# Bias products over all 128 rows, plain final scatters and a new order of the attention steps in a two-FFN-and-attention kernel

## The edit

- The bias products of both FFNs and of the weight preparation use all 128 contraction rows; the rows past 24 are zero. The selector's load grows from 48 to 256 KB.
- The inversion: the tile table is one comparison instead of a comparison and a product, and the token number goes into the row table as a second scalar of the same instruction. The index is copied before the owners are reduced.
- The final output is put together in SBUF (VectorE adds normalised row times deviation to what ScalarE wrote as product times coefficient plus mean) and scattered plainly. The initial store of x to the output and the adding DMA are gone. A payload row grows from 130 to 133 words.
- The attention's constants are loaded before the first FFN's tiles instead of among them.
- ScalarE normalises all four blocks of an attention step; before, VectorE did two of them.
- The inversions of denominators, the rotations of k and the spreads take other places in the order of the attention; the start of both FFNs' tiles and the tables of the second are reordered too.

```diff
@@ -24,7 +24,8 @@
 EPS = 1e-5
 WSCALE = 64.0
 BPARTS = 3 * EXPERTS
-PAY = D + 2
+IDX, COEF, MEAN, STD = D + 1, D + 2, D + 3, D + 4
...
@@ -91,10 +92,10 @@
     h[:, H_ONES:H_ONES + P] = 1
     h[:, H_IOTA:H_IOTA + P] = np.arange(P)
     h[:, H_NEGID:H_NEGID + P] = -np.eye(P)
-    sel = np.zeros((BPARTS, EXPERTS, P), np.float16)
+    sel = np.zeros((P, EXPERTS, P), np.float16)
     for e in range(EXPERTS):
-        sel[:, e, 0] = WSCALE * (expert[:BPARTS] == e)
-    return f, h, sel.reshape(BPARTS, EXPERTS * P)
+        sel[0:BPARTS, e, P - 1] = WSCALE * (expert[:BPARTS] == e)
+    return f, h, sel.reshape(P, EXPERTS * P)
 
...
-        std = [sb(f"std{u}", [P, n]) for u, (_, n) in enumerate(UNITS)]
+        mv = [sb(f"mv{u}", [P, n, 2]) for u, (_, n) in enumerate(UNITS[:U_F1])]
+        std = [sb(f"std{u}", [P, n]) for u, (_, n) in enumerate(UNITS[:U_F1])]
         rstd = sb("rstd0", [P, NB]), sb("rstda", [P, NB]), sb("rstd1", [P, NB])
         shift = sb("shift0", [P, NB]), sb("shifta", [P, NB]), sb("shift1", [P, NB])
...
+        std += [pay[:, t0:t0 + n, STD] for t0, n in UNITS[U_F1:]]
         xrT = sb("xrT", [P, 4, STEP])
...
+            sp.dma_start(lepe_b[:], lepe_in).then_inc(attn_loaded, 16)
+            sp.dma_start(taps[:], taps_in.to_broadcast([P, TAPS, P])).then_inc(attn_loaded, 16)
...
-                if n == RW:
-                    sp.dma_start(cf[:, C_MASK:], cf_in[:, C_MASK:]).then_inc(attn_loaded, 16)
-                    sp.dma_start(wattn[:], wattn_in).then_inc(attn_loaded, 16)
-                    sp.dma_start(lepe_b[:], lepe_in).then_inc(attn_loaded, 16)
-                    sp.dma_start(taps[:], taps_in.to_broadcast([P, TAPS, P])).then_inc(attn_loaded, 16)
...
@@ -338,10 +339,6 @@
             sp.dma_start(rows1[PADBASE:ROWS1, :].rearrange("(b p k) w -> p b (k w)", p=P, k=PADROWS),
                          flat[:, None, :].to_broadcast([P, 2, PADROWS * PAY])).then_inc(cleared, 16)
 
-            for a in range(4):
-                sp.wait_ge(x_updated, a + 1)
-                sp.dma_start(out[a * STEP:(a + 1) * STEP, :].rearrange("(t p) d -> p t d", p=P), x[:, 4 * a:4 * a + 4, :]
-                             ).then_inc(out_set, 16)
             sp.wait_ge(tables_ready, 2)
             for i in range(EARLY):
                 load_weights(NT + i)
@@ -355,9 +352,8 @@
                 if i == FIXED:
                     sp.wait_ge(fixed_ready, 1)
                 load_rows(NT + i)
-            sp.wait_ge(out_set, 64)
             for s in range(RY):
-                sp.wait_ge(added[s], 16 * len(range(s, NT, RY)))
...
+            nc.gpsimd.memset(bias[:], 0.0).then_inc(bias_cleared, 1)
...
-                    out=ringX[:, n % RX, 0:D], out_offset=None, in_=rows0,
+                    out=ringX[:, n % RX, 1:D + 1], out_offset=None, in_=rows0,
...
-            pool.wait_ge(out_set, 64)
             for i in range(NT):
                 n = NT + i
-                pool.wait_ge(y_copied, n + 1)
+                pool.wait_ge(y_summed, i + 1)
                 nc.gpsimd.indirect_dma_start(
-                    out=out, out_offset=bass.IndirectOffsetOnAxis(ap=ringX[:, n % RX, D:D + 1].bitcast(U32), axis=0),
-                    in_=ybuf[:, i % RY, :], in_offset=None, bounds_check=TOKENS - 1, oob_is_err=False,
-                    compute_op=ALU.add).then_inc(added[i % RY], 16)
+                    out=out, out_offset=bass.IndirectOffsetOnAxis(ap=ringX[:, n % RX, IDX:IDX + 1].bitcast(U32), axis=0),
+                    in_=ybuf[:, i % RY, :], in_offset=None, bounds_check=TOKENS - 1, oob_is_err=False).then_inc(placed[i % RY], 16)
...
                             sc.wait_ge(y_stored[q], 16 * 4)
-                    nc.scalar.activation(ybuf[:, i % RY, :], bank[3 + n % 2][:, 0:D], ACT.Copy,
-                                         scale=ringX[:, n % RX, D + 1:D + 2]).then_inc(y_copied, 1)
+                    nc.scalar.activation(ybuf[:, i % RY, :], bank[3 + n % 2][:, 0:D], ACT.Identity,
+                                         scale=ringX[:, n % RX, COEF:COEF + 1], bias=ringX[:, n % RX, MEAN:MEAN + 1]).then_inc(y_copied, 1)
...
 
                 if a == 0:
                     sc.wait_ge(rows0_written, 64)
-                normalize(U_ATT + a, 1, (4 * a + 2, 4 * a + 3), lambda t: xn[:, t, :]).then_inc(att_xn[1], 1)
+                normalize(U_ATT + a, 1, range(4 * a, 4 * a + 4), lambda t: xn[:, t, :]).then_inc(att_xn, 1)
...
             sc.dma_start(cf[:, C_BASIS:C_MASK], cf_in[:, C_BASIS:C_MASK]).then_inc(basis_loaded, 16)
-            sc.dma_start(sel16[0:BPARTS, :], sel_in).then_inc(basis_loaded, 16)
+            sc.dma_start(sel16[:], sel_in).then_inc(basis_loaded, 16)
...
@@ -623,28 +618,30 @@
             means(1)
             for a in range(2):
                 if a:
+                    spread(a)
                     deviations(U_ATT + a + 2)
-                values(a + 1)
-                spread(a)
-                if a == 0:
+                    values(a + 1)
+                else:
+                    values(a + 1)
+                    spread(a)
                     deviations(U_ATT + a + 2)
                 normalize_attention(a + 2)
                 norm_attention(a + 2)
                 gates(a + 1)
                 means(a + 2)
+            spread(2)
             raw_copy(4, 0, 5)
             deviations(U_F1)
             raw_copy(5, 1, 5)
             values(3)
-            spread(2)
             nc.scalar.activation(spare[:, 3:4], eps[:], ACT.Exp)
             payload(0)
             probability(1, 0, 8, ld1)
             gates(3)
             nc.scalar.activation(spare[:, 4:5], eps[:], ACT.Sqrt)
-            deviations(U_F1 + 1)
             spread(3)
             raw_copy(6, 2, 5)
+            deviations(U_F1 + 1)
...
                 tile3 = [P, NB, NT]
-                link(nc.vector.tensor_tensor(intilef[:], cf[:, None, C_TILE:C_TILE + NT].to_broadcast(tile3),
-                                             posqf[:, :, None].to_broadcast(tile3), ALU.is_equal))
-                nc.vector.tensor_tensor(intile[:], intilef[:], cf[:, C_TOKEN:C_TOKEN + NB, None].to_broadcast(tile3), ALU.mult)
+                nc.vector.tensor_tensor(intile[:], cf[:, None, C_TILE:C_TILE + NT].to_broadcast(tile3),
+                                        posq[:, :, None].to_broadcast(tile3), ALU.is_equal)
                 for t in range(NB):
-                    nc.vector.tensor_scalar(inrow[:, t, :], iota16, pospf[:, t:t + 1], None, ALU.is_equal).then_inc(inrow_ready, 1)
+                    nc.vector.tensor_scalar(inrow[:, t, :], iota16, pospf[:, t:t + 1], cf[:, C_TOKEN + t:C_TOKEN + t + 1],
+                                            ALU.is_equal, ALU.mult).then_inc(inrow_ready, 1)
 
             def owners0():
 
                 tile3 = [P, NT, 2 * EXPERTS]
                 link(nc.vector.tensor_tensor(over[:], cum[:].rearrange("p l e -> p (l e)")[:, None, :].to_broadcast(tile3),
...
                 nc.vector.tensor_copy(idx[:], bank[5][:, 3 * P:3 * P + NT]).then_inc(idx_ready, 1)
+                link(nc.vector.tensor_reduce(owner[:], over[:], X, ALU.add))
                 link(nc.vector.tensor_scalar(owner8[:], owner[:], float(EXPERTS), -float(EXPERTS), ALU.is_ge, ALU.mult))
                 link(nc.vector.tensor_tensor(owner[:], owner[:], owner8[:], ALU.add))
                 nc.vector.tensor_scalar(isrow[:, 0:NT], owner[:], float(EXPERTS - 1), cf[:, C_PART + 2:C_PART + 3], ALU.min, ALU.is_equal)
...
+            def owners1(i0, count):
 
                 tile3 = [P, count, EXPERTS]
-                o, r = over1[:, 0:count, :], rowf[:, 0:count]
+                o = over1[:, 0:count, :]
                 n = NT + i0
                 nc.vector.tensor_tensor(jump[:, 0:EXPERTS - 1], offset[:, 1:EXPERTS], offset[:, 0:EXPERTS - 1], ALU.subtract)
...
                 link(nc.vector.tensor_tensor(have[:], run[:], base, ALU.subtract))
                 link(nc.vector.tensor_copy(icnt[:], have[:]))
                 link(nc.vector.tensor_scalar(iwhole[:], icnt[:], -P, None, ALU.bitwise_and))
                 link(nc.vector.tensor_tensor(left[:], iwhole[:], early[:], ALU.subtract))
+
+            def late_offsets():
+
                 link(nc.vector.tensor_tensor_scan(cum1[:], ones1[:, 0:EXPERTS], left[:], 0.0, ALU.mult, ALU.add))
                 link(nc.vector.tensor_tensor(first1[:], cum1[:], left[:], ALU.subtract))
                 link(nc.vector.tensor_tensor(offset[:], base, first1[:], ALU.subtract))
                 link(nc.vector.tensor_tensor(offset[:], offset[:], early[:], ALU.add))
+
+            def late_owners():
+
+                owners1(EARLY, MID)
+
+            def late_rows():
+
                 rows_from(EARLY, MID, early[:, 0:1])
-                fixed_rows()
 
             def bias_rest(part, out):
 
...
+            def add_rows(i):
+
+                n = NT + i
+                v.wait_ge(y_copied, n + 1)
```

(110 more changed lines are left out.)

19 lines of the change are left out of this document (8 added, 11 removed).

## The program it belongs to

```python
def ffn(x):                                   # x: [tokens, 128], already normalised
    probs = softmax(x @ Wr + br)              # 8 experts
    e = argmax(probs)                         # one expert for each token
    h = gelu(x @ W1[e] + b1[e])               # 512
    return (h @ W2[e] + b2[e]) * max(probs)

def attn(x):                                  # sequences of 256, 8 heads of 16
    q, k, v, g = x @ Wq.T, x @ Wk.T, x @ Wv.T, x @ Wg.T
    q, k = rope(q), rope(k)
    num = q @ (k.T @ v) * s + sum(v)
    den = q @ sum(k) * s + seq_len
    return ((num / den + conv5(v) + b) * g) @ Wo.T

x = x + 0.5 * ffn(layernorm(x))
x = x + attn(layernorm(x))
x = x + 0.5 * ffn(layernorm(x))
```

## Baseline

| what | us |
|---|---|
| median of three runs | 225.44 (223.99 to 225.64) |
| profiled execution, its own time | 220.87 |
| profiled execution, span | 219.0 |
| TensorE matmuls busy in the span | 189.3 (86%) |
| VectorE busy | 121.2 (55%) |
| ScalarE busy | 105.7 (48%) |
| GpSimd busy | 100.6 (46%) |

### Its profile

How to read it: one execution, slowest core, us unless ns; L and a number is a source line. 1 busy time by engine, 2 the same in 40 slices (tenths; PEclk the granted TensorE clock), 3 DMA queues, 4 the chain that set the end, 5 groups by cost and what they waited for, 6 DMA issues and landing times.

```text
span 219.0 us, 4784 instructions
## 1 busy us (share of the span) xinstructions
PE 189.3 (86%) x1566; PEld 146.2 (67%) x1566; DVE 121.2 (55%) x460; ACT 105.7 (48%) x260; POOL 100.6 (46%) x128
## 2 busy tenths in 40 slices
PE   7999959989999987999989998559569999999900
PEld 3743338979999975656858675444358999999800
DVE  0977944332334379789988679687583543111000
ACT  3646755444554775322234653946323655555400
POOL 5091077775611754710000005762533687777860
PEclk9988988999999999999999969965976999999985
DMA  6999043996763531149999301235312355422220
GB/s 168 365 393 312 5 162 119 306 363 181 159 244 132 183 85 48 51 149 386 382 380 377 108 0 40 81 98 215 88 35 52 40 72 73 58 48 39 18 19 0
DMA packets 26864, 33.03 MB, mean 151 GB/s; under 512 B 3512, under 2 KB 17976, under 8 KB 26840
## 3 DMA queue, kind: packets, MB, share of 16 engines
q1 hardware_dynamic: 18192, 26.05, 34.0%
q0 software_dynamic: 5072, 4.68, 12.0%
q10 hardware_dynamic: 3576, 2.00, 3.4%
HBM read 11.13 MB, written 15.23 MB: 120 GB/s over the span
## 4 chain that ended last, share of the span: by engine, by line
PE 60%; DVE 12%; DMA 11%; POOL 5%; issue 4%; ACT 2%; SPq 2%; POOLq 1%; DVEq 0%
PE bank L1162 18%; PE bank L1149 4%; PE bank L1120 4%; PE bank L1150 4%; PE bank L1151 4%; POOL w1f L402 3%; DMA ring<-table 3%; PE bank L1100 3%; PE bank L1160 3%; DMA ringX<-rows 2%; PE bank L1137 2%; PE bank L1227 2%; PE bank L1229 2%; PE bank L1228 2%; DMA x<-x_in 2%
## 5 line engine op out<-in xcount | busy, mean ns | idle before, releaser
L1162 PE MATMUL bank<-ring,act 128*128 128x128 f32 x304 | 45.3, 293 | 0.0
L428 POOL DMA_INDIRECT out<-ybuf,ringX x23 | 36.1, 1571 | 16.2 <-issue 8.2
L1162 PEld LDWEIGHTS bank<-ring,act 128*128 128x128 f32 x304 | 37.8, 195 | 2.6
L854 DVE TENSOR_TENSOR xl<-bank,xh 128x128 f16<-128x128 f32 x46 | 13.4, 291 | 45.8 <-ACT xh L468 45.7
L421 POOL DMA_INDIRECT rows<-pay,pos x16 | 15.7, 981 | 50.1 <-DVE pos L786 39.3
L474 ACT ACTIVATE act<-bank 128x512 f32<-128x512 f32 x46 | 27.5, 597 | 15.4 <-PE bank L1151 12.1
L395 POOL DMA_INDIRECT ringX<-rows,idx x23 | 22.5, 979 | 20.0 <-DVE idx L771 10.2
L1149 PE MATMUL bank<-xh,ring 128*128 128x128 f16 x152 | 29.4, 228 | 2.0 <-issue 1.2
L1150 PE MATMUL bank<-xl,ring 128*128 128x128 f16 x152 | 29.3, 228 | 0.0
L1151 PE MATMUL bank<-xh,ring 128*128 128x128 f16 x152 | 29.2, 228 | 0.0
L468 ACT CAST xh<-bank 128x128 f16<-128x128 f32 x46 | 12.2, 266 | 33.8 <-PE bank L1137 33.8
(11 more groups left out here) (228 smaller groups left out, 400.7 us busy)
## 6 DMA issues: line engine op xcount, KB each, us to landing
rows<-padrow SPq DMA_DIRECT2D x4, 2080.0 KB, 16.0
ring<-table SPq DMA_DIRECT2D x13, 512.0 KB, 3.7
w1f<-w_in SPq DMA_DIRECT2D x4, 512.0 KB, 7.9
table<-w_in SPq DMA_DIRECT2D x4, 512.0 KB, 11.1
ringX<-rows SPq DMA_DIRECT2D x23, 65.0 KB, 1.9
sorted_y<-ybuf ACTq DMA_DIRECT2D x7, 192.0 KB, 3.1
x<-x_in SPq DMA_DIRECT2D x4, 256.0 KB, 5.3
rows<-xn SPq DMA_DIRECT2D x4, 256.0 KB, 5.2
```

Of the source, the lines that this page charges most:

```text
L428: nc.gpsimd.indirect_dma_start(out=out, out_offset=bass.IndirectOffsetOnAxis(ap=ringX[:, n % RX, D:D + 1].bitcast(U32), axis=0), in_=ybuf[ ...
L1162: last = nc.tensor.matmul(o, act[:, n % RING, c * P:(c + 1) * P], weights_of(n)[1][:, c * P:(c + 1) * P], start=False, stop=(c == HC - 1))
```

## A guess before measuring

TensorE was taken to pace both FFNs, with VectorE nearly full in the attention. The terms 8.3 + 1 + 1 + 1 + 1.7 + 0.8 = 13.8 us led from 225.4 to 211.6 us; 211.8 us was predicted, within 207.5 to 217.

## Timing with the edit

The kernel now needs 6.2% less time.

The changed kernel takes 211.09 us (median of 10 runs, 208.76 to 218.18), the kernel before 224.73 us (10 runs, 222.20 to 229.16). The ratio is 0.9385, with a 95% interval of 0.9327 to 0.9443. It is 13.6 us faster; 211.8 us was predicted.

The account below looks back on a forecast made before the run.

Parts of the forecast that it names:

- The gap of the 24-row product: Both FFNs: about 0.1 us lost either side of each 24-row bias product; 128 rows save 0.19 us a tile, 8.3 us.
- Nearly all tiles are paced by TensorE: Both FFNs: TensorE paces about 44 of the 46 tiles, so closing the gaps gives 8.3 us.
- the early constants and the opening of the second FFN: Attention constants loaded earlier and the second FFN's opening: about 0.8 us gained together.
- The inversion and the opening: Inversion, with fewer VectorE operations and faster weight products, ends about 1 us earlier; weight-preparation gaps give perhaps 1 us more.
- The attention, 1 us expected: Attention: eight normalisations moved to ScalarE take 2.4 us from VectorE; with the new order, 1.0 us is counted.
- The end, 1.7 us expected: Final scatters: plain transfers free 1.4 us of queue and 0.6 us of duration, less 0.3 us for VectorE's addition.
- The 1.4 us of queue: GpSimd at the end: the last scatter waits for the one before; plain scatters free 1.4 us of this queue.
- The way to slower: Second FFN: VectorE's hop delays row buffers, some 0.3 us on each of 23 tiles; 228 us if unpaid; slower 0.02.
- The other half of that rival: Bias products: the gaps belong to operand types, not rows, so nothing pays for the hop; 228 us; slower 0.02.

## Looking back

### Why the time was right and its terms were not

**What made it faster.** The main cause is the 128 contraction rows of the bias products: from one tile to the next it is 1.78 us in place of 2.02 us, on 46 tiles. They needed the attention's constants out of the way. Put into the kernel before together with early loads of the constants, they took it from 227.19 to 217.30 us, 9.9 us. Put back to 24 rows in the changed kernel, they cost 8.9 us (220.83 against 211.97 us; 9.5 us in the two FFNs of the traces). Alone they gave nothing that can be measured (223.72 us against 225.78 us, ratio of the comparable runs 1.010, 0.995 to 1.026): the faster tiles ran into the constants' loads and waited for weights, and the attention behind them became 5.4 us longer at a lower granted clock. The rest of the gain, some 4 to 5 us, is not divided by any run. What the traces show of it is a shorter start of the second FFN (1.9 us), shorter attention steps (2.5 us) and a shorter end (0.9 us), less what the opening of the kernel and the start of the attention lost. With two blocks of norms given back to VectorE the kernel was 3.3 us slower, but 2.1 us in its trace lie in the last attention step, at a lower granted clock.

**The gap of the 24-row product.** The prediction had about 0.1 us lost on either side of each of the 46 products, 0.19 us a tile, 8.3 us in all. The mechanism is right, the size was low: tiles went from 2.02 to 1.78 us apart, 0.24 us. Each side gave 0.09 us, as read, and another 0.06 us came from the eight float32 pieces behind, which took 1.00 us from their start to that of the next turning and now take 0.94 us. The type of the operands is out as a cause: the product is still bfloat16 among float16 and float32 ones, and its neighbours now start 0.06 us away. The Trainium skill, "TensorEngine Tiling (Array Packing)", Key Properties, says that changing the tiling mode drains TensorE; if going from 128 rows to 24 and back is such a change, the trace agrees, with 0.15 us on either side of a product on 24 rows and 0.06 us on either side of one on 128. That it is the drain and nothing else, no run here shows. The zero rows themselves cost next to nothing: a weight load of 24 rows took 91 ns and one of 128 rows 98 ns. The Trainium skill, "TensorE: Matmul & The Clock Gate", LDWEIGHTS, says that a load's time goes by columns and not by contraction rows, and these two figures are within 7 ns of it.

**That the saving arrives by itself.** This was taken for granted and is the step that failed, though the whole change hid it. "Nearly all tiles are paced by TensorE" held at 2.02 us a tile; at 1.78 us other things reach the same tiles. With the 128 rows alone TensorE waited 3.3 us for one weight tile whose transfer took about 7.7 us beside the constants' loads. The prediction gave the early constants and the opening of the second FFN together 0.8 us. The constants were worth 4.5 us in the first FFN once the tiles were fast (43.14 to 38.61 us), where with tiles on 24 rows it is 0.4 us (43.87 us with late constants, 43.48 us with early ones and the rest of the change), and the second FFN's opening was worth about 1.9 us. A price read from the waits of the slow kernel was too low here: the slack that TensorE's own pace had covered was not counted.

**The inversion and the opening, 2 us expected with the weight preparation.** The first bias product came 1.2 us later, but not because of the inversion. From the splitting of the positions (posp) to the first gather it is 5.97 us in the kernel before, 5.82 us with 128 rows and the old inversion, and 5.56 us in the changed kernel:

```profile
21.44 0.17 DVE L753 TENSOR_SCALAR posp<-pos 128x16 int32<-128x16 int32 x1
...
27.41 1.17 POOL L395 DMA_INDIRECT ringX<-rows,idx  x1 [10.22 <-DVE idx L771]
```

```profile
22.36 0.17 DVE L750 TENSOR_SCALAR posp<-pos 128x16 int32<-128x16 int32 x1
...
27.92 1.17 POOL L392 DMA_INDIRECT ringX<-rows,idx  x1 [9.83 <-DVE idx L766]
```

So it gained 0.4 us, less than expected, since a part of it grew: one operation of 0.54 us and a conversion did go, and the weight preparation ran at 1.29 us an expert in place of 1.50 us, but the 16 comparisons that make the row table took a second scalar operand, and each went from 247 to 314 ns, all sixteen from 2.69 to 3.65 us. The prediction counted the instruction that went and not the one that grew. What was lost lies on either side of the inversion. Ahead of it 0.9 us was lost: that first operation starts at 22.36 us in place of 21.44 us. In the other traces it starts anywhere from 20.6 to 23.3 us, and at 20.9 us in one whose opening is the changed kernel's, so this loss can't be put down to the change. Behind it, from the turning of the third tile to the first bias product, it is 3.04 us in place of 2.32 us: the granted clock was low for all of it in the changed kernel (float16 products 0.107 us apart) and back to full after 1.2 us in the kernel before (0.055 us apart).

**The attention, 1 us expected.** From the last tile of the first FFN to the first of the second it became 2.3 us longer, not shorter. The steps between the updates of x did gain: from the first to the fourth the changed kernel took 36.5 us and the kernel before 39.0 us. Only 0.4 us of this is shown to be VectorE's relief from the norms, since with two blocks given back to it the first step took 11.9 us in place of 11.5 us and the second 16.8 us in both (12.6 and 17.3 us before); the new order has the rest of these two. With the norms divided the three steps took 39.0 us again, but 2.1 us of that loss lie in the third, at a granted clock of 0.74 against 0.84, and whether the norms bring on that clock is not shown. With the attention of the kernel before, that step took 9.1 us at 0.84 and 11.4 us at 0.70.

The loss is 3.8 us ahead of the first update, 29.0 us from the last tile in place of 25.2 us, and 1.0 us behind the fourth, where the second FFN's new opening comes later to its first bias product (and is then faster). The four normalisations in a row, 1.65 us in place of 0.88 us, are not the cause of the first: with the norms divided it is 28.8 us as well, and with the 128 rows and early constants in the kernel before, norms and order as they were, already 27.8 us. Most of it is the granted clock. The first 24 products of the step took 1.35 us in the kernel before and 2.52 us in the changed one (first and next product of each):

```profile
84.59 0.23 PE L1219 MATMUL bank<-wah,xah 128*128 128x128 f16 x1 [0.34 <-DVE xal L950]
...
85.94 0.38 PE L1227 MATMUL bank<-xah,wah 128*128 128x512 f16 x1
```

```profile
82.28 0.27 PE L1251 MATMUL bank<-wah,xah 128*128 128x128 f16 x1
...
84.80 0.47 PE L1259 MATMUL bank<-xah,wah 128*128 128x512 f16 x1
```

The table by stretch, of the kernel before and then of the changed one (busy us of PE, PEld, DVE, ACT, POOL; clock; DMA), has the clock there:

```profile
84.00:86.00 2.00, 1.67 (x29) 1.58 (x28) 1.84 (x6) 1.71 (x5) 1.30 (x2) 1.00 0.00 0
```

```profile
82.00:84.00 2.00, 2.00 (x20) 2.00 (x20) 0.17 (x1) 1.54 (x5) 1.45 (x2) 0.50 0.12 33
```

The turning ahead of them (0.63 and 1.11 us) and the four float32 products (0.68 and 1.19 us) ran longer too, so the clock is about 2.1 us of the 3.8 us. It fell after a stretch with little to do: between 76 and 82 us TensorE had been busy 2.88 of 6 us in the changed kernel, and 5.18 us in the kernel before, which still had tiles. Fast tiles end earlier, but the sorting back of their results, one indirect transfer of GpSimd after another, does not shorten with them: from the last bias product to the first turning of the attention it is 2.1 us before, 2.6 us with the 128 rows and early constants, and 3.3 us in the changed kernel.

**The end, 1.7 us expected.** It became 0.9 us shorter in the pair of traces, and 1.8 us when the plain scatter came on top of the 128 rows (12.9 to 11.1 us). The scatter is 0.98 us as counted, 0.57 us less. The 1.4 us of queue did not come free: the last scatter still starts 2.28 us after its tile's copy, where it was 2.41 us, since the last tiles are now 1.00 us apart and a scatter with its gap needs 1.28 us. The 1.8 us are more because with the old scatter and fast tiles the queue of GpSimd would have grown further: at 1.55 us and 0.30 us between two it needs 1.85 us a tile, more than the 1.78 us that TensorE now takes. In the kernel with 128 rows, early constants and the adding scatter, the last product's result was copied at 204.33 us and its scatter started 3.5 us later:

```profile
204.33 0.37 ACT L496 ACTIVATE ybuf<-bank,ringX 128x128 f32<-128x128 f32 x1 [0.63 <-PE bank L1163]
205.94 1.55 POOL L428 DMA_INDIRECT out<-ybuf,ringX  x1 [0.30 <-issue]
207.79 1.55 POOL L428 DMA_INDIRECT out<-ybuf,ringX  x1 [0.30 <-issue]
```

**The way to slower.** The prediction's strongest rival was that the hop through VectorE delays the row buffers, 0.3 us on each of 23 tiles. At most it is seen once: TensorE waited 1.35 us for rows at 179.96 us, 1.4 us in all, and only 0.8 us in a second trace of the same kernel. Put on top of the 128 rows and early constants, the hop and the plain scatter together left the waits for rows at 4.3 us where they had been 4.0 us. The other half of that rival, that the gaps belong to the operand types, is refuted above.

**Why the sum still held.** It was 13.8 us (to 211.6 us, where 211.8 us was forecast), and the medians differ by 13.6 us. Too little was counted for the tiles' pace, for the constants and for the second FFN's opening, too much for the kernel's opening, the attention and the end, and the granted clock was not counted at all. That the errors cancelled is luck; the total is no evidence for the terms.

### What to carry to other kernels

A small product with few contraction rows between full ones can cost more than its own time, here 0.24 us a tile: try it padded to all rows with zeros, and read the distances between starts, which show the cost and the gain. When the pace of the busiest engine is raised by a tenth, look at each transfer and queue that was just fast enough (here a weight ring at 512 KB for two tiles, beside the constants' loads, and a scatter of 1.85 us a tile), and move those in the same change, or the gain may not arrive. When a stage becomes longer, set the same products of both traces side by side at their granted clocks, before an order of work is blamed. When an instruction takes over the work of another, count what it grows by, times the number of times that it runs.

### What the runs showed of the hardware

- A bfloat16 product on 24 rows between products on 128 rows lost 0.09 us on either side, and the float32 products behind it 0.06 us more.
- VectorE's comparison of 128 float16 columns with one scalar operand took 247 ns, and with a second one, a product, 314 ns.
- The same 24 float16 products of 128 columns took 1.35 us at a granted clock of 1.00 (2.4 GHz) and 2.52 us at 0.50 (1.2 GHz).
- Weight loads of 512 KB landed in 3.2 us (median of the changed kernel) and in 7.7 us with the attention's constants loaded beside them.
- An indirect scatter that adds took GpSimd 1.55 us, a plain one of the same rows 0.98 us; a normalisation of four blocks on ScalarE took 1.65 us.
